# Reordering a few instructions in a fused cross-attention and mixture-of-experts kernel

## What was changed

Five places are touched. (1) The four units of the first half: from the second on, TensorE takes all passes with the high weights first, and waits for the low weights only ahead of the eight passes that need them. (2) In the first unit period with `SECOND` tokens, ScalarE normalises the first tile of the next block between the silu and the high part of the fourth unit. (3) In the first quad step (k = 0) ScalarE copies product 5 of the fourth quad ahead of the high parts of the fifth piece and of one mid. (4) In the same step VectorE combines the second gate piece and sums piece 3 ahead of the low part of the down weights, and makes the mid C21 three to seven operations earlier. (5) At the change of pairs the low part of mid C21 moves ahead of one low part of x.

```diff
--- before.py
+++ after.py
@@ -797,12 +797,18 @@
                 return w_raw[:, m, :, :]
 
             def unit(n, f, tokens=WHOLE):
+                unit_silu(n, f, tokens)
+                unit_high_part(n, f, tokens)
+
+            def unit_silu(n, f, tokens):
                 u = n * FT + f + EARLIER
                 act.wait_ge(gu_mm, u + 1)
                 act.wait_ge(mid_made, u - 1 + UNIT_CREDIT)
                 nc.scalar.activation(silu[:, f % 2, tokens], gate_up[:, 2 * (f % 2), tokens], ACT.Silu)\
                   .then_inc(silu_made, 1)
-                act.wait_ge(mid_made, u + 1 + UNIT_CREDIT)
+
+            def unit_high_part(n, f, tokens):
+                act.wait_ge(mid_made, n * FT + f + EARLIER + 1 + UNIT_CREDIT)
                 if tokens == WHOLE:
                     act.wait_ge(down_mm, n * TT + BLOCK_CREDIT)
                 nc.scalar.activation(mid_hi[:, f, tokens], mid[:, f % 2, tokens], ACT.Copy).then_inc(hi_made, 1)
@@ -927,8 +933,14 @@
                 if more:
                     copy_outT(n + 2, tiles)
                 unit(n, 2, tokens)
-                unit(n, 3, tokens)
-                for t in range(TT):
+                if tokens == SECOND:
+                    unit_silu(n, 3, tokens)
+                    normalise(n + 1, 0, more, n + 3)
+                    unit_high_part(n, 3, tokens)
+                else:
+                    unit(n, 3, tokens)
+                    normalise(n + 1, 0, more, n + 3)
+                for t in range(1, TT):
                     normalise(n + 1, t, more, n + 3)
                 for t in range(TT):
                     x_high_part(n + 1, t, gate_up[:, t, :])
@@ -1132,9 +1144,12 @@
                 mid_high_part(k, 0, C11)
                 copy_p1(j + 3)
                 if k == 0:
+                    copy_p5(j + 3)
                     piece_high_part(j + 4)
-                mid_high_part(k, 0, C22)
-                copy_p5(j + 3)
+                    mid_high_part(k, 0, C22)
+                else:
+                    mid_high_part(k, 0, C22)
+                    copy_p5(j + 3)
                 copy_u2(j + 3)
                 mid_high_part(k, 0, C21)
             for k in range(SWAP + 1, STEPS):
@@ -1748,8 +1763,8 @@
                     mid_low_part(k - 1, 1, C22)
                     make_mid(k - 1, 1, C21)
                     t_low_part(5, tx_lo[:, 1, :], x_back[:, 1, :], tx_hi[:, 1, :])
+                    mid_low_part(k - 1, 1, C21)
                     t_low_part(6, tx_lo[:, 2, :], x_back[:, 3, :], tx_hi[:, 2, :])
-                    mid_low_part(k - 1, 1, C21)
                     t_low_part(7, xT_lo[:, t3], x_back[:, 0, :], xT_hi[:, t3])
                     add_down(k - 1, 0)
                     t_low_part(8, tx_lo[:, 0, :], x_back[:, 2, :], tx_hi[:, 0, :])
@@ -1778,9 +1793,9 @@
                     piece_sums(j + 2)
                     piece_low_part(j + 2)
                     combine(k, GATE, 1, C12)
-                    wd_low_part(k)
                     combine(k, GATE, 1, C22)
                     piece_sums(j + 3)
+                    wd_low_part(k)
                     lora_a_low_part(k)
                     lora_b_low_part(k)
                     combine(k, UP, 0, C12)
@@ -1825,6 +1840,8 @@
                     piece_sums(j + 4)
                 mid_low_part(k, 0, C12)
                 make_mid(k, 0, C22)
+                if k == 0:
+                    make_mid(k, 0, C21)
                 mid_low_part(k, 0, C11)
                 piece_low_part(j + 4)
                 mid_low_part(k, 0, C22)
@@ -1832,7 +1849,8 @@
                     wd_low_part(k)
                 if lora:
                     add_lora(k)
-                make_mid(k, 0, C21)
+                if k != 0:
+                    make_mid(k, 0, C21)
                 combine(k, UP, 1, C12)
                 mid_low_part(k, 0, C21)
                 make_mid(k, 1, C12)
@@ -1987,6 +2005,28 @@
                                               small_ident[:, :])
                 ins.then_inc(logits_mm, 1)
 
+            def first_half_unit(f):
+
+                pe.wait_ge(mid_made, FIRST_HALF * FT + f - 1 + EARLIER + UNIT_CREDIT)
+                pe.wait_ge(w_hi_made, f + 1)
+                p = f % 2
+                cols = slice(f * P, (f + 1) * P)
+                x_hi, x_lo = block_of(xT_hi, 0), block_of(xT_lo, 0)
+                for m in range(2):
+                    dst = gate_up[:, 2 * p + m, FIRST]
+                    for k in range(KT):
+                        nc.tensor.matmul(dst, w_hi[:, m, k, cols], x_hi[:, k, FIRST], start=(k == 0), stop=False)
+                        nc.tensor.matmul(dst, w_hi[:, m, k, cols], x_lo[:, k, FIRST], start=False, stop=False)
+                if f < 3:
+                    pe.wait_ge(w_gu_ready, f + 1)
+                if f >= 2:
+                    pe.wait_ge(w_rest_ready, f - 1)
+                for m in range(2):
+                    for k in range(KT):
+                        ins = nc.tensor.matmul(gate_up[:, 2 * p + m, FIRST], w_lo[:, m, k, cols], x_hi[:, k, FIRST],
+                                               start=False, stop=(k == KT - 1))
+                ins.then_inc(gu_mm, 1)
+
             def unit(n, b, f, tokens=WHOLE, tiles_made=None):
                 pe.wait_ge(mid_made, n * FT + f - 1 + EARLIER + UNIT_CREDIT)
                 p = f % 2
@@ -2207,16 +2247,14 @@
                 transpose_x2(0, t, tiles[:, SIM_BANK[t], :])
             pe.wait_ge(outT_ready, 4)
             pe.wait_ge(kvT_ready, 2)
-            for f in range(FT):
-                if f < 3:
-                    pe.wait_ge(w_gu_ready, f + 1)
-                if f >= 2:
-                    pe.wait_ge(w_rest_ready, f - 1)
+            pe.wait_ge(w_gu_ready, 1)
+            unit(FIRST_HALF, 0, 0, FIRST, 2)
+            for f in range(1, FT):
                 if f == FT - 1:
                     for t in PAIRS[1]:
                         pe.wait_ge(sim_read, t + 1)
                         transpose_x2(0, t, tiles[:, SIM_BANK[t], :])
-                unit(FIRST_HALF, 0, f, FIRST, 2 if f == 0 else None)
+                first_half_unit(f)
 
             def first_expert(n, more, tokens=WHOLE):
                 a = n + 1
```

## What the kernel has to compute

```python
def reference(x, ctx, Wk, bk, gamma, beta, Wg, Wu, Wd, Ga, Gb, Ua, Ub, Da, Db, Wr, temperature):
    # x: 4 x 512 x 512, ctx: 4 x 512 x 128, 8 experts of 512 x 512, LoRA of rank 64 on two of them, all float32
    x = x + attention_map(layernorm(x), ctx, Wk, bk, gamma, beta)   # kv, out = p kv, sim = out kv^T, norm, softmax
    h = layernorm(x)
    weights = router(h, Wr, temperature)                            # 4 x 512 x 8
    gate = einsum('btd,edf->ebtf', h, Wg);  gate[:2] += h @ Ga @ Gb
    up   = einsum('btd,edf->ebtf', h, Wu);  up[:2]   += h @ Ua @ Ub
    mid  = silu(gate) * up
    out  = einsum('ebtf,efd->ebtd', mid, Wd);  out[:2] += mid[:2] @ Da @ Db
    return x + einsum('bte,ebtd->btd', weights, out)
```

## The kernel as it stood

| what | value |
|---|---|
| median of three runs | 1048.17 us (1047.19 to 1048.35) |
| the profiled execution's own time, its span | 1048.26 us, 1046.5 us |
| TensorE matmuls busy | 1030.5 us, 98% |
| VectorE, ScalarE, GpSimd busy | 763.8 us (73%), 463.8 us (44%), 76.1 us (7%) |
| granted TensorE clock, mean | 0.998 |
| chain that ended last | TensorE 85%, VectorE 8%, issue 2%, ScalarE 2%, DMA 1% |

### Its profile

One profiled execution on the slowest core, in us unless ns is written; L12 is line 12 of the kernel. 1 busy time (PEld: TensorE's weight loads), 2 busy tenths in 40 slices (PEclk: granted clock), 3 DMA queues, 4 the chain that ended last, 5 costly groups with the idle time before them and its releaser, 6 DMA issues.

```text
span 1046.5 us, 12591 instructions
## 1 busy us (share of the span) xinstructions
PE 1030.5 (98%) x4641; PEld 843.0 (81%) x4641; DVE 763.8 (73%) x1292; ACT 463.8 (44%) x712; POOL 76.1 (7%) x105
## 2 busy tenths in 40 slices
PE   7999999999999999999999999999999999998998
PEld 5887787878888888888888888888888888886787
DVE  7878678877484865749487686877868685868784
ACT  5654363453443443435335343534535362635530
POOL 2511121100000000000100001000000000000000
PEclk9999999999999999999999999999999999999999
DMA  9410104348566473955735453545264445441132
GB/s 304 152 51 1 81 21 161 96 106 297 185 214 248 171 241 136 297 201 196 266 101 181 116 168 127 175 161 181 98 216 119 183 94 206 131 161 40 48 134 81
DMA packets 97629, 160.85 MB, mean 154 GB/s; under 512 B 5600, under 2 KB 66208, under 8 KB 96672
## 3 DMA queue, kind: packets, MB, share of 16 engines
q1 hardware_dynamic: 90656, 120.13, 35.6%
q0 software_dynamic: 6624, 39.85, 10.4%
q10 hardware_dynamic: 288, 0.07, 0.0%
HBM read 105.99 MB, written 54.03 MB: 153 GB/s over the span
## 4 chain that ended last, share of the span: by engine, by line
PE 85%; DVE 8%; issue 2%; ACT 2%; DMA 1%; POOL 0%; SPq 0%; DVEq 0%; ACTq 0%
PE gate_up L2044 15%; PE gate_up L2045 15%; PE gate_up L2046 15%; PE tiles L1930 6%; PE tiles L1931 6%; PE tiles L1932 6%; PE tiles L2063 4%; PE tiles L2062 4%; PE tiles L2064 4%; PE gate_up L2001 2%; PE gate_up L2002 2%; PE gate_up L2007 2%; PE tiles L1966 1%; DVE piece_lo L1421 1%; DMA wd_raw<-in_wd_dram 1%
## 5 line engine op out<-in xcount | busy, mean ns | idle before, releaser
L2044 PE MATMUL gate_up<-xT_hi,piece_hi 128*128 128x512 f32 x448 | 175.1, 391 | 4.2 <-DVE piece_lo L1421 3.7
L2045 PE MATMUL gate_up<-xT_hi,piece_lo 128*128 128x512 f32 x448 | 174.6, 390 | 0.0
L2046 PE MATMUL gate_up<-xT_lo,piece_hi 128*128 128x512 f32 x448 | 174.6, 390 | 0.0
L2044 PE MATMUL gate_up<-tx_hi,piece_hi 128*128 128x512 f32 x336 | 131.7, 392 | 1.1 <-DVE gates L1450 0.5
L2046 PE MATMUL gate_up<-tx_lo,piece_hi 128*128 128x512 f32 x336 | 131.3, 391 | 0.0
L2045 PE MATMUL gate_up<-tx_hi,piece_lo 128*128 128x512 f32 x336 | 131.3, 391 | 0.0
L1421 DVE TENSOR_TENSOR piece_lo<-piece,piece_hi 128x1024 fp32r<-128x1024 f32 x96 | 101.4, 1097 | 29.1 <-ACT piece_hi L955 28.4
L968 ACT ACTIVATE gate_up<-gate_up 128x512 f32<-128x512 f32 x56 | 32.6, 582 | 186.3 <-PE gate_up L2046 124.3
L2044 PEld LDWEIGHTS gate_up<-xT_hi,piece_hi 128*128 128x128 f32 x448 | 84.1, 188 | 23.8 <-DVE piece_lo L1421 4.4
L1930 PE MATMUL tiles<-wd_hi,mids_hi 128*128 128x512 f32 x256 | 99.7, 390 | 0.4 <-DVE mids_lo L1503 0.4
L1931 PE MATMUL tiles<-wd_lo,mids_hi 128*128 128x512 f32 x256 | 99.6, 389 | 0.0
(11 more groups left out here) (214 smaller groups left out, 1915.9 us busy)
## 6 DMA issues: line engine op xcount, KB each, us to landing
piece_spill<-piece_hi POOLq DMA_DIRECT2D x20, 896.0 KB, 4.3
piece_spill<-piece_lo POOLq DMA_DIRECT2D x20, 896.0 KB, 6.5
piece_hi<-piece_spill SPq DMA_DIRECT2D x20, 896.0 KB, 4.5
piece_lo<-piece_spill SPq DMA_DIRECT2D x20, 896.0 KB, 6.4
piece<-merged SPq DMA_DIRECT2D x28, 256.0 KB, 3.3
piece<-in_wg_dram SPq DMA_DIRECT2D x24, 256.0 KB, 4.3
piece<-in_wu_dram SPq DMA_DIRECT2D x24, 256.0 KB, 6.3
merged<-lora_w SPq DMA_DIRECT2D x6, 1024.0 KB, 6.1
```

Of the source, the lines that this page charges most:

```text
L2044: nc.tensor.matmul(dst, w_h, x_h, start=first and kt == 0, stop=False, skip_group_check=True)
L2045: nc.tensor.matmul(dst, w_l, x_h, start=False, stop=False, skip_group_check=True)
L2046: ins = nc.tensor.matmul(dst, w_h, x_l, start=False, stop=last and kt == 1, skip_group_check=True)
```

## A guess before measuring

The prediction took TensorE, busy for 98% of the span, to bound the kernel. Its terms, 0.1 + 0.1 + 1.0 + 0.4 = 1.6 us off 1048.2, gave 1046.6 us, range 1045.3 to 1048.2.

## Timing with the edit

The kernel needs nearly the same time, 0.23% less.

| | before | after |
|---|---|---|
| median, 20 runs each | 1049.27 us | 1046.61 us (1046.04 to 1048.27) |
| ratio | | 0.9977, 95% interval 0.9970 to 0.9984 |
| the profiled execution's own time, its span | 1048.26, 1046.5 us | 1046.28, 1044.5 us |

The ratio makes the kernel faster by 2.4 us (0.0023 x 1049.27), between 1.7 and 3.1 us. The difference of the two medians is 2.7 us, and the two profiled executions differ by 2.0 us in span.

What follows compares the result with a forecast made beforehand.

Steps and rivals of the forecast that it cites:

- First units: First unit period: two low-weight waits, 0.8 us, go, but transposes still wait for ScalarE's normalise steps; 0.1 us counted.
- the earlier normalise step at 67 us: Next normalise steps, from 67.28 us: the first uses part of ScalarE's idle time, the last ends almost as before; 0.1 us.
- First quad step: First quad step: three TensorE waits behind VectorE and ScalarE work should go, 1.0 us expected to be kept.
- the three waits that go there: First quad step: combine of gates (L1450) 0.5 us, copy of product 5 (L973) 0.2, last multiply of first mids (L1462) 0.3.
- From there TensorE runs without a wait until the change of pairs: After the first quad step's three removed waits: no further TensorE wait, so the 1.0 us is kept.
- Change of pairs: Change of pairs: the low part of mids (L1503) moves ahead of one operand step; 0.4 us.
- The way it could have turned slower: Early multiply (L1462) delays the fifth piece's low part past the next quad's start: about 3 us wait, 1049.6 us; slower 0.07.

Runs made afterwards that it cites:

- the two moves in the second half of that step: Only the early copy of product 5 and early last multiply of the first mids, against the kernel before: 1049.22 us, ratio 0.9995.

## Afterwards

### Why the direction was right and two of its steps were not

**The main cause.** The changed kernel is 2.4 us faster (1.7 to 3.1) since TensorE, busy for 98% of the span, no longer stands still at four places in the quads. By the starts of its matmuls in the profile these waits had cost 0.79 us (a gate combine behind the low part of the down weights), 0.50 (the copy of product 5), 0.54 (the last multiply of the first mids, behind the LoRA additions) and 0.70 (a low part at the change of pairs); 0.79 us were given back in two new waits at the start of the fifth quad (they end at 237.49 and 239.30 us), and the first unit period brought 0.12. That is 0.12 + 0.79 + 0.50 + 0.54 - 0.79 + 0.70 = 1.9 us, beside 2.0 between the two profiled executions. With one part at a time the traces show the same sizes: 0.8 us with the low part of the down weights alone, 0.3 with the two moves in the second half of that step, 0.7 with the change of pairs alone, 0.12 with the first units alone, 1.9 together. The ratio of the runs has 0.4 us more than the two traces, and its interval holds both. Part of it may lie in the clock: 16 of the 20 runs of the changed kernel had a mean granted clock of 0.998 or more, but only 12 of 33 runs of the kernel before, taken at another time. At 0.998 the medians are 1046.58 and 1048.34 us, at 0.997 1048.13 and 1049.90, so at either 1.8 us apart. Whether the change has a part in that or it is chance stays open.

**First units: right.** The prediction counted next to nothing (0.1 us) for the 0.8 us of waits for the low weights, since the transposes behind them wait for ScalarE's normalise steps. The wait moved as a whole: TensorE reached the third unit 0.83 us earlier (31.53 instead of 32.36 us), its wait for the normalise step grew from 0.2 to 0.8 us, and the transposes started at 35.34 instead of 35.33 us. The reordering on TensorE brought nothing, not even the 0.1 us allowed for it; the earlier normalise step at 67 us brought its 0.12.

**First quad step: 1.0 us was predicted and 1.0 came, by two errors that cancel.** That the total fits is luck. The prediction priced the three waits that go there at the idle times in the profile's list of waits, 0.5 + 0.2 + 0.3. They were worth 0.79 + 0.50 + 0.54 = 1.8 us, since a matmul is listed as 0.39 us long while matmuls follow each other every 0.23 us: a wait also costs the overlap of 0.16 us, and the first matmul behind it holds the next one up by 0.11 us more (0.34 us to the next start instead of 0.23). By the Trainium skill, "TensorE: Matmul & The Clock Gate", section "Step-by-step: what each phase is for", the drain of one matmul overlaps the fill of the next, so that a stream runs at a shorter spacing than the latency of one. The trace agrees: 0.23 us from start to start beside 0.39 us listed for one.

**"From there TensorE runs without a wait until the change of pairs": this step failed.** It was said of the stretch behind the three waits, as the reason for keeping all of their 1.0 us. TensorE came to the fifth quad 2.1 us earlier than before, and VectorE, still in the LoRA additions until 236.8 us, had not made two combines that the second and the third product from there need. It gave 0.79 us back, in two waits that no list shows: behind the modelled end of a matmul less than 0.15 us is left over. With the LoRA additions moved behind those combines, TensorE kept its pace there and was some 0.8 us further on in the trace. The multiply was moved out from behind the additions, but what TensorE needed next was a combine that still stood behind them.

**Change of pairs: right in kind, 0.4 us predicted, 0.70 measured,** by the same price of a wait: a low part of a mid was moved ahead of one low part of x. With that move alone the kernel took 1048.46 us beside 1049.50, and the trace gained 0.7 us at that place.

**The sum.** The prediction took 1.6 us off 1048.2, the median of three runs; 20 runs put the kernel before at 1049.27. The time it names, 1046.6 us, was hit by luck: a base 1.1 us too low and a gain 1.1 us too small (1.6 us beside the 2.7 between the medians) cancel. The change is clear of noise and beyond 0.2% by its middle value (0.23%), which had a chance of one in four; waits priced by the starts, without the two new ones, would have given 0.2 + 1.8 + 0.7 = 2.7 us, past the bound of 2.1 us. The way it could have turned slower, a multiply at the head of VectorE's queue that delays the low part of the fifth weight piece past the start of its quad, did not come about: that low part ran from 231.89 to 233.98 us, and the quad started at 235.85 us.

### What to carry to other kernels

Price a short wait of a saturated TensorE from the starts of the matmuls around it, not from the idle time listed: here each was worth about 0.27 us more, and two new ones, 0.38 and 0.41 us, were not listed at all. Before counting a removed wait, look for what the engine would wait for next: the same in-order queue that delayed one operand usually holds the following one too. When a gain is two parts in a thousand, compare traces matmul by matmul, place by place, since medians of eleven runs can't tell 0.3 from 0.8 us.

### What the runs showed of the hardware

The spans of single executions differ by more than some parts of the change, at two places that no part touches. One is after TensorE's long wait near 952 us (3.7 us in each kernel), when its granted clock falls to half, from 2.4 to 1.2 GHz, and matmuls start 0.43 us apart. How long it stays there differs by execution. The kernel before, and then the kernel with the down weights' low part alone (window, its length, busy time and count of each engine, mean granted clock, DMA share, GB/s):

```profile
950.00:965.00 15.00, 11.30 (x43) 8.79 (x43) 13.53 (x22) 7.79 (x11) 0.00 (x0) 0.89 0.12 35
```

```profile
950.00:965.00 15.00, 11.29 (x38) 8.78 (x37) 12.67 (x21) 6.87 (x10) 0.00 (x0) 0.77 0.07 22
```

TensorE got through 38 matmuls instead of 43, and the lead of 0.9 us that this execution had at 950 us was gone at 961 us: its span is 1046.7 us, longer than the 1046.5 of the kernel before, although its median is 1.07 us lower. The kernel with the change of pairs alone had the same 0.77 and the same span. The other place is the first 20 us: the same matmul of the attention starts at 18.96 us with the down weights' low part alone and at 19.83 with the two moves of the second half of the first quad step alone, and what is lost there is never made up.
